# Identity multiplies put between the last routing gates and the first expert tile

### Which function is being tuned?

```python
x = x + jnp.tanh(g_xattn[0]) * _L0_xattn_ref(_layernorm(x), ctx_4096, ...)
x = x + jnp.tanh(g_ffn[0])   * _L0_ffn_ref(_layernorm(x), ...)
x = x + jnp.tanh(g_xattn[1]) * _L1_xattn_ref(_layernorm(x), ctx_4096, ctx_4096, ...)
x = x + jnp.tanh(g_ffn[1])   * _L1_ffn_ref(_layernorm(x), ...)

def _L1_ffn_ref(x, gate_w, gate_b, expert_w, expert_b):
    xf = x.reshape(-1, x.shape[-1])                       # 1024 x 512
    selected = jnp.argmax(softmax(xf @ gate_w.T + gate_b), axis=-1)
    out = 0
    for j in range(8):
        yj = xf @ expert_w[j].T + expert_b[j]
        out = out + jnp.where((selected == j)[:, None], yj, 0.0)
    return out
```

### What was edited?

TensorE's program gets 67 more matmuls in six places. Each multiplies the identity (128x128, fp32r) by 512 columns of an expert's weight block that lies in SBUF by then, and writes PSUM bank 6, which nobody reads after this point. They wait for no semaphore of their own and signal none.

```diff
+            def keep_warm(n):
+
+                for _ in range(n):
+                    pe.matmul(bank[6], identr, blocks[:, NE - 5, 0, 0, :], start=True, stop=True)
+
             def rank(first, last, acc):
...
             gate1(B - 2)
+            keep_warm(16)
             rank(B - 2, B - 1, bank[0][:, 0:NE])
+            keep_warm(2)
             norm_T(B - 1)
+            keep_warm(3)
             gate1(B - 1)
+            keep_warm(6)
             rank(B - 1, B, bank[1][:, 0:2 * NE])
-
+            keep_warm(16)
             pe.wait_ge(sorted_made, 1)
             pe.wait_ge(places_made, 3)
...
+            keep_warm(24)
             pe.wait_ge(blocks_made, 1)
             tile_blocks = [block_of(j) for j in range(2)]
```

### What does the profiler show before the change?

The page is one execution under the profiler, slowest core; times in us unless marked ns, Lnnn a source line. Parts: engine busy times, 40 slices in busy tenths (PEclk is TensorE's granted clock), DMA queues, the critical chain, the costliest instruction groups (busy, mean ns, idle before and its releaser), DMA issues.

```text
span 1099.1 us, 15737 instructions
## 1 busy us (share of the span) xinstructions
PE 1031.4 (94%) x5835; PEld 857.1 (78%) x5835; DVE 609.6 (55%) x1069; ACT 515.5 (47%) x1187; POOL 418.9 (38%) x334
## 2 busy tenths in 40 slices
PE   7999999999999999999999999989999888886498
PEld 5888788888888888888888888767878656665386
DVE  6712345555555555555555556855658578886443
ACT  4322345555555555555555545533132577775232
POOL 2400433333333333333333323536205476664254
PEclk9999989999999999999999999999999899999599
DMA  9836622222222222222222222321002111112220
GB/s 293 245 105 193 192 85 87 88 86 85 79 93 86 88 83 88 85 87 84 84 88 85 87 84 95 98 77 49 1 1 68 49 58 41 57 49 86 60 95 21
DMA packets 80698, 97.87 MB, mean 89 GB/s; under 512 B 8670, under 2 KB 43230, under 8 KB 80624
## 3 DMA queue, kind: packets, MB, share of 16 engines
q1 hardware_dynamic: 78224, 92.66, 27.2%
q0 software_dynamic: 2400, 4.21, 1.2%
HBM read 77.70 MB, written 22.81 MB: 91 GB/s over the span
## 4 chain that ended last, share of the span: by engine, by line
PE 83%; DVE 6%; ACT 3%; issue 3%; DMA 2%; POOL 2%; SPq 0%; POOLq 0%; DVEq 0%; ACTq 0%
PE PS L438 23%; PE PS L439 23%; PE PS L440 23%; PE PS L1687 5%; PE PS L1999 4%; PE PS L1582 1%; DVE work L1436 1%; ACT work L1066 1%; PE PS L1874 1%; DVE max L1443 1%; PE PS L1861 1%; POOL work L792 1%; PE PS L1912 1%; PE PS L1978 1%; DVE arena L1261 1%
## 5 line engine op out<-in xcount | busy, mean ns | idle before, releaser
L438 PE MATMUL PS<-arena 128*128 128x512 f32 (+1 forms) x1016 | 375.4, 370 | 16.2 <-DVE arena L1150 7.6
L440 PE MATMUL PS<-arena 128*128 128x512 f32 (+1 forms) x1016 | 370.9, 365 | 0.0
L439 PE MATMUL PS<-arena 128*128 128x512 f32 (+1 forms) x1000 | 364.9, 365 | 0.0
L730 POOL TENSOR_TENSOR work<-work,rinv 128x1024 f32<-128x1024 f32 x64 | 121.3, 1896 | 339.3 <-DVE rinv L1252 339.3
L438 PEld LDWEIGHTS PS<-arena 128*128 128x128 f32 x1016 | 193.4, 190 | 54.3 <-issue 10.6
L440 PEld LDWEIGHTS PS<-arena 128*128 128x128 f32 x1016 | 193.1, 190 | 31.2
L439 PEld LDWEIGHTS PS<-arena 128*128 128x128 f32 x1000 | 190.6, 191 | 28.3
L940 ACT ACTIVATE work<-PS,nmax 128x256 f32<-128x256 f32 x256 | 119.2, 471 | 68.3 <-DVE nmax L1236 68.3
L1236 DVE TENSOR_REDUCE nmax<-PS 128x2 f32<-128x512 f32 x128 | 87.7, 686 | 78.6 <-PE PS L440 78.6
L933 ACT CAST arena_end<-PS 128x512 fp32r<-128x512 f32 x64 | 37.5, 586 | 179.8 <-PE PS L440 179.8
L438 PE MATMUL PS<-arena,arena_end 128*128 128x512 f32 x264 | 108.8, 412 | 2.2 <-DVE arena_end L1245 1.5
(11 more groups left out here) (171 smaller groups left out, 1342.2 us busy)
## 6 DMA issues: line engine op xcount, KB each, us to landing
arena<-Kscr SPq DMA_DIRECT2D x64, 256.0 KB, 3.0
arena<-Vscr SPq DMA_DIRECT2D x64, 256.0 KB, 2.7
raw<-in_Wq SPq DMA_DIRECT2D x32, 256.0 KB, 3.6
Kscr<-arena SPq DMA_DIRECT2D x32, 256.0 KB, 2.8
Vscr<-arena SPq DMA_DIRECT2D x32, 256.0 KB, 2.9
raw<-in_Wo SPq DMA_DIRECT2D x32, 256.0 KB, 3.6
raw<-in_expertT SPq DMA_DIRECT2D x32, 256.0 KB, 2.8
XR<-XW SPq DMA_DIRECT2D x8, 257.0 KB, 3.8
```

The source lines that it names most:

```text
L438: pe.matmul(acc, w[0], m[0], start=first, stop=False)
L439: pe.matmul(acc, w[0], m[1], start=False, stop=False)
L440: return pe.matmul(acc, w[1], m[0], start=False, stop=last)
L730: pool.tensor_tensor(pr, pr, rinv[:, c % 2, :].unsqueeze(2).broadcast_to([P, QUAD, KEYS]), ALU.mult).then_inc(p_norm, 1)
```

### What were the times without the change?

| what | value |
|---|---|
| time, median of 3 runs (lowest, highest) | 1099.95 us (1098.48, 1100.78) |
| the profiled execution: its own time, its span | 1100.93 us, 1099.1 us |
| mean granted clock of TensorE, as a share of full speed | 0.976 |
| TensorE busy | 1031.4 us (94% of the span) |
| TensorE's share of the chain of waits that ended last | 83% |
| granted clock from 1005 to 1010 us, and from 1010 to 1015 us | 1.00, 0.97 |
| granted clock in each stretch of 5 us from 1015 to 1045 us | 0.50 |
| granted clock from 1050 to 1060 us | 1.00 |

### What happened to the run time?

New time over old: 0.997, so close to no change.

| | before | with the change |
|---|---|---|
| median time, 10 runs each | 1099.51 us | 1096.16 us |
| lowest to highest | 1098.31 to 1100.78 us | 1093.02 to 1099.19 us |
| ratio (95% interval) | | 0.997 (0.9958 to 0.9982) |
| profiled execution: own time, span | 1100.93, 1099.1 us | 1095.3, 1093.6 us |
| mean granted clock | 0.976 | 0.993 |

The kernel became faster by 0.3%, some 3.35 us by the medians. The lines of the source have moved: the added matmuls are line 1942, the ranks 1947 and 1949, the index matmuls 1972 (they were 1963), the transposes of the tiles 1988, a tile's bias matmul 2003 and its twelve matmuls 2009.

What follows compares the result with a forecast made beforehand. A serial chain across the engines, with TensorE's short pieces at half clock, was taken to set the end. Savings of 3.3 + 0.5 + 1.2 - 0.3 = 4.7 us gave 1095.3 us, range 1093.0 to 1098.6 us.

Steps and rivals of the forecast that it cites:

- The chain ahead of the first tile: From the last transposes to the index matmuls: full clock saves 3.3 us, the ranks 0.5 us, less 0.3 us for overrun.
- the last transposes, the last gate and the index matmuls halve: On the chain before the first tile: from 1.10, 1.89 and 3.61 us, 3.3 us saved if the clock stays full.
- the ranks: The two ranks, on the chain before the first tile: an estimated half microsecond more saved at full clock.
- matmuls that run over: Added matmuls after the first sixteen, ending about when the next data arrive: 0.3 us allowed for those running late.
- The first tile: Its twelve matmuls save 1.8 us, transposes just ahead some 0.6 us; half of 2.4 us counted, as the clock may fall.
- the sixteen matmuls: The first added matmuls, in TensorE's idle stretch: 3.7 us at full clock, fitting inside the 4.46 us wait.

### Why was the prediction right in its direction, and where it was too high?

**The main cause.** The gain is TensorE's clock. After the last gate but one TensorE used to wait 4.46 us, the granted clock went to 0.50 and stayed there for about 30 us, and a chain of short TensorE pieces that other engines wait for ran at half speed. With the added matmuls the clock stays at 1.00 up to the first tile. The same 67 matmuls in the same places but 8 columns wide left the clock at 0.50, and the time went back to that of the kernel before (ratio 1.0003, interval 0.9993 to 1.0012).

The Trainium skill, "TensorE: Matmul & The Clock Gate", Part 1, says that TensorE's clock has two levels, that the low one is the default and that activity releases it. The traces agree: the granted clock was 0.50 in each 5 us from 1015 to 1045 us before the change and 1.00 in each from 1000 to 1035 us with it, and eight gate matmuls took 1.89 us at the one and 1.03 us at the other.

**The chain ahead of the first tile: right in its sum, in part by luck.** The prediction said that the last transposes, the last gate and the index matmuls halve, worth 3.3 us, and the ranks give 0.5 us, less 0.3 us for matmuls that run over. Measured on the chain: from 1.10 to 0.63, from 1.89 to 1.03 and from 3.61 to 1.97 us, together 2.97 us. The last rank gave 0.51 us (1.04 to 0.53 us); the rank before it is not on the chain in either of these two executions. From the transposes of the last sequence's rows to the start of the second tile's transposes it took 3.4 us less (35.38 to 31.94 us), against the 3.5 us forecast. It came so near because two errors cancelled: the halves were 0.33 us too high, and the 0.3 us for running over was not paid in this execution, where the gate and the last rank started 0.05 us after their data, as before the change.

**The first tile: the term that failed.** The prediction counted half of 2.4 us there, as a gap without added matmuls might let the clock fall. It did fall, in both profiled executions of the change: TensorE waited 2.7 us for the second tile's gather, and in the first of them the first tile's twelve matmuls took 4.58 us where they had taken 4.53 us. Instead of 1.2 us the first tile gave 0.24 us (5.89 to 5.65 us from the second tile's transposes to the third's), which is no more than executions differ by: with the matmuls 8 columns wide, which left the clock at 0.50, this part took 5.55 us. With ten more matmuls in that gap the clock held in the one execution profiled, the twelve took 3.01 us, and 1.6 us more were gained; so the doubt was sound, and counting on half of the gain in spite of it was the error. The whole of it was sized too high as well: with the clock held, this part became 1.84 us shorter (5.89 to 4.05 us), not 2.4 us. In the first execution the clock went down some 2 us after the wait had ended, at about 1036.8 us, with the tile's matmuls already running.

**The longest added group bought half a microsecond at most in the traces.** The 24 matmuls between the index matmuls and the first tile were part of the idea, and the prediction gave no sum for them apart. Left out, they made no difference between two executions that had the same clock ahead of the gates: from the transposes of the last sequence's rows (line 1895) to the end of the span it took 92.11 us without them and 92.10 us with them. Against the other execution with them, the part from the index matmuls on was 0.46 us longer without them. The medians were further apart, 1097.65 us without them against 1096.16 and 1096.62 us with them, but their intervals overlap (0.9966 to 0.9988 against 0.9958 to 0.9982 and 0.9962 to 0.9985), so that the times leave open whether the group is worth more. Behind the index matmuls the chain waits for the gathers, and the clock fell before the first tile's end with the 24 or without. Whether they are needed once the gap behind them is filled was not tried.

**What was not seen: added matmuls as an obstacle.** The prediction set the sixteen matmuls, 3.7 us, against the wait of 4.46 us. That wait is not the same in each execution. In one of the two executions of the change that were profiled the clock had fallen ahead of the gates, the gate ran late, and the rank and the last transposes stood behind the added matmuls, the transposes for about 1.4 us with their data ready. From the transposes of the last sequence's rows to the end of the span it took 94.24 us before the change, 90.60 us in one execution of it and 92.10 us in this one; 1.1 of the 1.5 us between the two arose ahead of the index matmuls. How often this happens was not measured; of the four profiled executions with the sixteen at full width it happened in two. The spread of the times does not settle it: ten runs of the change lay between 1093.0 and 1099.2 us and ten of the kernel before between 1098.3 and 1100.8 us, but 29 more runs of the kernel before lay between 1097.3 and 1102.5 us. It may also be why the medians gained 3.35 us, and 2.74 us in ten more runs, where the better of the two executions shows 3.64 us.

Together: forecast 4.7 us, measured 3.35 us by the medians, inside the range. Of the 3.64 us of the profiled pair, 3.44 us lie ahead of the second tile's transposes and 0.24 us in the first tile, and the rest lost 0.04 us.

### What carries over to other kernels?

Where TensorE waits on a chain of short steps, read the granted clock of that stretch before its busy share: pieces at 0.50 that other engines wait for are worth somewhat under half their length (here 43 to 46%). Here matmuls of 512 columns into an unread bank held the clock, and the same ones of 8 columns did not. The fill worked only up to the next open gap of 2.7 us, and filling that one brought the first tile to full clock; so fill up to where the dense work starts, or expect its first microseconds at half clock. A fixed number of added matmuls is work in an in-order queue: size each group below the shortest wait that executions show, not below the wait of one trace. That smaller groups hold the clock as well was not tried.

### What did the runs show of the hardware that was not expected?

With the added matmuls 8 columns wide, TensorE is listed as busy for 4.76 of the 5 us from 1015 us on, and the clock, which had fallen before, stayed at 0.50; with 512 columns it is listed as busy for 4.68 us, and the clock stayed at 1.00. The clock need not fall in the wait itself: in one execution of the change TensorE waited 2.72 us until 1034.94 us, and the clock fell at about 1036.8 us, with TensorE at work, and was back at about 1040.2 us. In the other it fell at about 1036.0 us, within a wait of 2.71 us that ended at 1037.41 us. The same instructions ahead of the gates met a fall of the clock in two of the five profiled executions with added matmuls (0.53 from 1005 to 1010 us in one) and not in the others; in the two executions of the change, a matmul of 512 columns there took 0.63 us in the one and 0.39 us in the other. The Trainium skill, "TensorE: Matmul & The Clock Gate", Part 1, says that one kernel can show different numbers of slow matmuls from run to run; these two executions agree with it.
